# An audio tower on eight cores: layer 1's first queries and keys packed on the chip, its negated maxima transposed on TensorE, and a new table of priorities

## The chip, the cores and the metric

One Trainium2 chip, all 8 cores, one sample of the batch on each core. The time is that of the slowest core in microseconds of device time, median of several runs. The profile is one execution, read on its slowest core (core 7).

## What is computed

For each sample (128 channels, 750 time steps) the reference computes, with D = 256 and 16 heads of 16:

```python
h = tok(x)                      # exponential moving average both ways, then a projection to 750 x 256
h = h + attn0(layernorm(h))     # causal attention, q/k/v projections, softmax, output projection
h = h + moe(layernorm(h))       # layernorm again inside, top-1 of 8 experts of 64 hidden, gelu
h = h + attn1(layernorm(h))     # causal attention with rotary q and k
h = h + int8_ffn(layernorm(h))  # rounded to int8 by rows and columns, 256 x 256
```

The choice of the expert and the rounding to int8 make small errors large, so the kernel keeps scores near fp32: each query and key is split into three bf16 parts (high, middle, low) and the products that matter are summed in one bf16 matmul.

## The kernel before, in words

**Tiles.** The 750 positions are 6 blocks of 125 (`TB`), two blocks to a part (`TP` = 250), three parts. An attention head's queries and keys lie in `qp` and `kp` as 96 rows (`KROWS` = 6 strips x 16) of bf16 by 250 positions: the strips repeat high, middle and low so that one matmul over 96 rows gives six of the nine products. Rows 96 to 98 of `qp` hold the negated row maximum in three bf16 parts, against ones in `kp`, so that the scores arrive with the maximum taken off and ScalarE only has to take `Exp`.

**Stages of a layer's attention.** (1) The maxima: `max_` on TensorE (L855, L859 adds the causal mask by a matmul with `identb` for short rows) computes scores by queries into a PSUM bank, and VectorE takes the row maximum (L1434 a plain reduce, L1431 with the mask added on the way). The work goes in rounds: two of 8 heads for part 0, two of 8 for part 1, four of 4 for part 2. (2) `split_maxima` (L1452 to L1459) negates a round's maxima and splits them in three. (3) The shift: they are brought into rows 96 to 98 of `qp`. For layer 0's parts 0 and 1 (`SHIFTED_BY_PE`) TensorE transposes them into place, 8 transposes for 4 heads (L1081), and ScalarE copies 3 x 1000 elements out (`shiftpe`). For all other rounds (layer 0's part 2 and all of layer 1, 12 rounds) TensorE transposes the whole round once (L868), ScalarE copies it to `mt` and issues a DMA from its own queue (L1147, `shift`). (4) `scores` (L886): scores by keys into two PSUM banks `st`, `Exp` on ScalarE into `probs` (L1156), on the diagonal an `affine_select` on GpSimd (L1300). (5) `values` (L904) sums into `acc`, `sums` copies it out (L1101), `turn` transposes it and VectorE divides (L915, L1469, L1471).

**How queries and keys get to `qp` and `kp`.** In layer 0's part 0 it is done on the chip: `qk0` projects by positions, ScalarE and VectorE write the six strips of each head side by side into `grown` (`qk0`, `mid0`, `low0`, GpSimd's `copies`), and `pack` transposes them (L1071, 64 transposes of 125 x 96) into PSUM, from where ScalarE copies to `qp` and VectorE to `kp` (L1636). In all other parts, layer 1's part 0 among them, it goes through DRAM: TensorE transposes the rotated queries and keys `qr` (L820), ScalarE and VectorE make high, middle and low (`qk`, `mid`, `low`: L1101, L1402, L1414), `out` writes them to the DRAM tensor `spread` (L738), and `strips` reads them back in 12 DMAs of one strip each (L749). `PIECES` says in how many writes: three for each part 0, one for parts 1 and 2. Both are issued by SyncE.

**Between the attentions** each part goes through output projection `wo` (L783), layernorms, `logit`, `w1` (L954), `w2` (L965), and `qktok` (L973), layer 1's projection, whose rotation is three VectorE operations a block (L1506, L1510, L1516). These matmuls are fp32. `norm` steps are applied by VectorE or ScalarE according to `BY_VECTOR`.

**What sets the order.** `all_steps` lists the steps with their needs, `WORK` gives each step's engines and costs, and `program` runs a list scheduler over them once, before the kernel is built: at each moment the free engine takes the ready step with the longest way to the end (`way`) plus a hand-set bonus from `FIRST`. The result is a fixed instruction order for each engine (`walk`); at run time each engine waits in order. `FROM` gives earliest times to a few steps. PSUM banks go round in two rings, three banks for the search (M) and two for all else (D), in TensorE's order.

## Time and profile before

| | us |
|---|---|
| median of 3 runs (306.98 to 308.97) | 307.61 |
| the profiled execution, whole time | 306.0 |
| its span on the slowest core (core 7) | 304.0 |
| spans of the 8 cores | 298.0 to 304.0 |

The whole time is 2.0 us more than the span of the slowest core. Busy time of an engine is not its load: matmuls are pipelined, and a row such as "x8, 0.62" lasts until the last one has drained. "Idle before" is time of the engine before the row, with the instruction that ended it.

### The profile page before, as it was taken

How to read it: one execution, taken by the hardware profiler on the slowest of the kernel's cores; microseconds unless marked ns; L12 is line 12 of the kernel's file. 1: busy time of each engine (PE TensorE's matmuls, PEld its weight loads, DVE VectorE, ACT ScalarE, POOL GpSimd, SP SyncE). 2: the span in 40 equal slices, each digit the busy share in tenths (PEclk: the TensorE clock that was granted, in tenths of full speed). 3: DMA queues.
4: the chain of work that ended last, by engine and by line, in shares of the span. 5: the costliest groups of instructions: out<-in, count | busy, mean ns of one | idle time of the engine just before them, and what ended most of it. 6: DMA issues, size and time to landing. Idle time of an engine off the chain costs nothing. (4 is left out here: it accounts for less than half of the span.)

```text
span 304.0 us, 6256 instructions; the slowest of 8 cores (298.0 to 304.0 us)
## 1 busy us (share of the span) xinstructions
PE 265.1 (87%) x2276; PEld 178.9 (59%) x2276; DVE 220.3 (72%) x675; ACT 176.1 (58%) x319; POOL 62.8 (21%) x125
## 2 busy tenths in 40 slices
PE   1968998999999999999788898699698999999932
PEld 1727886666567565666467477466566565755411
DVE  4568769998979997413555993599775999897265
ACT  8648756678657555796234343556354875577811
POOL 9251003321141130321004000331011320120120
PEclk9999999999999999999959999999879999999995
DMA  5000585880000000000037026100450001000101
GB/s 173 32 0 2 167 239 124 197 304 1 2 3 1 3 3 0 4 0 0 2 101 187 17 103 159 50 0 0 154 156 4 2 1 37 0 3 1 37 0 34
DMA packets 13638, 17.48 MB, mean 58 GB/s; under 512 B 1978, under 2 KB 11432, under 8 KB 13608
## 3 DMA queue, kind: packets, MB, share of 16 engines
q1 hardware_dynamic: 13188, 16.99, 19.8%
q8 instruction: 18, 0.29, 0.4%
q10 hardware_dynamic: 420, 0.10, 0.1%
q14 instruction: 12, 0.10, 0.1%
HBM read 12.38 MB, written 4.61 MB: 56 GB/s over the span
## 5 line engine op out<-in xcount | busy, mean ns | idle before, releaser
L1156 ACT ACTIVATE probs<-st 125x500 f32<-125x500 f32 x168 | 92.0, 588 | 46.4 <-PE st L886 45.0
L1431 DVE CUSTOM_DVE_ANT_0 bank<-bank,causal 125x500 f32<-125x500 f32 (+1 forms) x128 | 76.9, 627 | 6.6 <-PE bank L855 6.3
L855 PE MATMUL bank<-kp,qp 96*125 96x250 bf16 (+1 forms) x384 | 69.7, 274 | 2.2 <-DVE mx L1431 1.1
L886 PE MATMUL st<-qp,kp 99*125 99x250 bf16 (+1 forms) x384 | 62.7, 270 | 4.3 <-ACT probs L1156 2.5
L1300 POOL TENSOR_SCALAR_AFFINE_SELECT probs<-probs 125x500 f32<-125x500 f32 x48 | 30.6, 639 | 159.7 <-ACT probs L1156 159.7
L855 PEld LDWEIGHTS bank<-kp,qp 96*125 96x125 bf16 x384 | 43.4, 138 | 23.8 <-DVE mx L1431 7.6
L904 PE MATMUL acc<-probs,va 125*17 125x250 f32 (+1 forms) x768 | 53.0, 356 | 0.7 <-ACT probs L1156 0.5
L886 PEld LDWEIGHTS st<-qp,kp 99*125 99x125 bf16 x384 | 39.4, 139 | 20.2 <-ACT probs L1156 13.6
L1434 DVE TENSOR_REDUCE mx<-bank 125x1 f32<-125x250 f32 (+2 forms) x88 | 41.6, 484 | 6.6 <-PE bank L859 4.3
L1101 ACT ACTIVATE xt<-bank 128x500 f32<-128x500 f32 (+4 forms) x24 | 13.0, 541 | 25.5 <-PE bank L775 16.2
L1393 DVE TENSOR_TENSOR res<-bank,res 125x256 f32<-125x256 f32 x20 | 8.4, 421 | 24.4 <-PE bank L966 16.5
L904 PEld LDWEIGHTS acc<-probs,va 125*17 125x17 f32 x768 | 13.7, 96 | 15.7 <-issue 8.6
L1431 DVE DVE_READ_ACCUMULATOR2_ANT mx<- 125x1 f32 x128 | 18.2, 142 | 0.0
L1281 POOL TENSOR_SCALAR veps<-mv 125x2 f32<-125x2 f32 x14 | 3.2, 227 | 58.3 <-DVE mv L1380 58.1
L795 PE MATMUL bank<-w_first,hidden 128*125 128x256 f32 x24 | 8.5, 533 | 6.7 <-DVE hidden L1334 6.7
L1101 ACT ACTIVATE qp<-bank 3x1000 bf16<-3x1000 bf16 (+1 forms) x12 | 11.7, 994 | 4.3 <-PE bank L1081 3.3
L783 PE MATMUL bank<-w_o,xt 128*125 128x256 f32 x40 | 11.9, 436 | 0.9 <-DVE rest L1402 0.7
L1101 ACT ACTIVATE os<-acc 128x250 f32<-128x250 f32 x24 | 9.2, 381 | 6.2 <-PE acc L904 6.2
L965 PE MATMUL bank<-w,hidden 128*125 128x256 f32 x48 | 11.8, 393 | 0.8 <-ACT hidden L1179 0.8
L954 PE MATMUL bank<-xt,w 128*128 128x250 f32 x48 | 12.0, 380 | 0.0
L795 PEld LDWEIGHTS bank<-w_first,hidden 128*125 128x125 f32 x24 | 6.4, 274 | 8.4 <-issue 6.7
L973 PE MATMUL bank<-w_qkv,xt 128*125 128x512 f32 x24 | 11.0, 600 | 0.0
(174 smaller groups left out, 371.0 us busy)
## 6 DMA issues: line engine op xcount, KB each, us to landing
qp<-spread SPq DMA_DIRECT2D x30, 125.0 KB, 2.9
kp<-spread SPq DMA_DIRECT2D x30, 125.0 KB, 3.0
spread<-parts SPq DMA_DIRECT2D x8, 375.0 KB, 4.0
w<-in_w SPq DMA_DIRECT2D x2, 512.0 KB, 8.9
w_qvk<-in_wqvk SPq DMA_DIRECT2D x1, 768.0 KB, 7.0
w_qkv<-in_wqkv SPq DMA_DIRECT2D x1, 768.0 KB, 10.6
spread<-parts SPq DMA_DIRECT2D x6, 125.0 KB, 3.1
w_o<-in_wo SPq DMA_DIRECT2D x2, 256.0 KB, 9.0
```

What stands on the lines that cost most here:

```text
L783: last = mm(o[0:TB, 0:D], xt[:, c, t * TB:(t + 1) * TB], weights[:, c], start=(c == 0), stop=(c == KC - 1))
L795: last = mm(o[0:TB, j * D:(j + 1) * D], way[:, t * TB:(t + 1) * TB], w_tok, start=(n == 0 and j == 0), stop=(n == 1), skip_group_check=True)
L855: last = mm(o[0:TB, j * n + k:j * n + k + w], qp[0:KROWS, p, h0 + j, i % BP * TB:(i % BP + 1) * TB], kp[layer][0:KROWS, (k0 + k) // TP, h0 ...
L886: last = mm(st[n % SBANKS][0:TB, j * nq:(j + 1) * nq], kp[layer][:, kb // BP, h, kb % BP * TB:(kb % BP + 1) * TB], qp[:, p, h, TP - nq:TP] ...
L904: last = mm(acc[32 * j:32 * j + DH + 1, a % ABANKS, TP - nq:TP], va[layer][:, kb, g * GH + j, :], probs[:, n % RING, j * nq:(j + 1) * nq], ...
L954: mm(to, w_1[:, k, m * 128:(m + 1) * 128], xt[:, k, tokens(p)], start=(k == 0), stop=False)
L965: mm(o[0:TB, 0:D], ghid[p % 2][:, m, j * TB:(j + 1) * TB], w_2[:, m, :], start=(m == 0), stop=False)
L1101: return nc.scalar.activation(o, i, ACT.Copy)
L1156: nc.scalar.activation(probs[:, chunk % RING, half * 500:(half + 1) * 500], st[n % SBANKS][0:TB, 0:500], ACT.Exp, scale=scale).then_inc(s_ ...
L1300: g.affine_select(out=o, in_=o, compare_op=ALU.is_ge, fill=0.0, base=0, pattern=[[0, GH], [1, TB]], channel_multiplier=-1).then_inc(s_mask ...
L1431: ins = v.tensor_tensor_reduce(o[0:TB, 0:n], o[0:TB, 0:n], causal[:, SPLIT * TB - n:SPLIT * TB], 1.0, NEG, ALU.add, ALU.max, to)
L1434: ins = v.tensor_reduce(to, o[0:TB, 0:nh * n].rearrange("p (h t) -> p h t", h=nh), AX.X, ALU.max)
```

## The change

Layer 1's part 0 is no longer sent through DRAM: new steps `high1`, `rest1`, `mid1`, `low1`, `copies1` write the six strips beside each other (into `grown1`, which shares the room of `parts`), and eight steps `pack1` (two blocks, two halves of the heads, queries and keys) transpose them on TensorE, 64 transposes in all. `SHIFTED_BY_PE` now holds all parts of layer 1, so only layer 0's part 2 (4 rounds) still uses the DMA. `BY_VECTOR` moves one layernorm application from VectorE to ScalarE and two the other way. The planner's costs for maxima and a few others, `LINE`, `HOP`, `FROM` and the whole table `FIRST` are new, and `FIRST` may now also hold a bonus for single steps (three-part keys), some 230 entries. Cut to its core:

```diff
--- before.py
+++ after.py
@@ -47,7 +47,7 @@
 NSTRIP = len(Q_PARTS)
 
 
-PIECES = (((0,), (1,), (2,)), ((0, 1, 2),), ((0, 1, 2),))
+PIECES = ((), ((0, 1, 2),), ((0, 1, 2),))
 KROWS = NSTRIP * DH
 SROWS = KROWS + 3
 
@@ -82,9 +82,9 @@
 SBANKS = 2
 ABANKS = 1
 BANKS = MBANKS + DBANKS
-SEARCH = ("max", "shift", "pack", "shiftpe")
-BY_VECTOR = {(0, 0), (0, 1), (0, 2), (1, 0), (2, 0), (3, 0)}
-SHIFTED_BY_PE = {(0, 0), (0, 1)}
+SEARCH = ("max", "shift", "pack", "pack1", "shiftpe")
+BY_VECTOR = {(0, 0), (0, 2), (1, 0), (1, 1), (2, 0), (3, 0), (4, 1)}
+SHIFTED_BY_PE = {(0, 0), (0, 1), (1, 0), (1, 1), (1, 2)}
 PRODUCTS = ("turn", "tok", "xt", "qk", "v", "ao", "wo", "logit", "mask", "w1", "w2", "qktok", "qt", "ffn", "bias1",
             "rhsturn", "rhsscale", "aofirst", "wofirst", "qk0")
 
@@ -136,9 +136,10 @@
 
 
 def max_work(layer, r, u):
-    _, _, together, _, n = UNITS[r][u]
-    return [("PE", together * n / 2200 + 0.06 * (together > 1)),
-            ("DVE", together * n / 960 + 0.07 + 0.9 * (u == len(UNITS[r]) - 1))]
+    i, _, together, k0, n = UNITS[r][u]
+    masked = together == 1 and k0 + n == (i + 1) * TB
+    return [("PE", n / 2300 if together == 1 else together * (n + TB) / 2250),
+            ("DVE", together * n / 960 + 0.07 + 0.06 * masked + 1.08 * (u == len(UNITS[r]) - 1))]
 
 
 
@@ -152,6 +153,8 @@
     "qk": lambda layer, w, p: [("PE", (1.7, 0.5)[layer]), ("ACT", 0.5), ("DVE", 0.6)],
     "qk0": [("PE", 1.75), ("ACT", 1.5), ("DVE", 1.0)], "mid0": [("ACT", 1.45)], "low0": [("DVE", 1.9)],
     "copies": [("POOL", 1.2)], "pack": lambda w, g: [("PE", 0.45), (("ACT", "DVE")[w], (0.9, 0.6)[w])],
+    "pack1": lambda w, half, t: [("PE", 0.45), (("ACT", "DVE")[w], (0.9, 0.6)[w])],
+    "high1": [("ACT", 1.3)], "rest1": [("DVE", 1.0)], "mid1": [("ACT", 1.65)], "low1": [("DVE", 2.1)], "copies1": [("POOL", 1.2)],
     "shiftpe": [("PE", 0.5), ("ACT", 0.9)],
     "mid": [("ACT", 0.55)], "low": [("DVE", 0.6)], "out": [("SP", 0.5)],
     "strips": lambda layer, w, p, piece: [("SP", ISSUE * len(strips_of(w, p, piece)))], "loads": [("SP", 2.0)], "loads2": [("SP", 1.5)],
@@ FIRST, FROM, LINE, HOP @@
-LINE = 2.8
-HOP = 0.1
+LINE = 3.1
+HOP = 0.05
...
-         ("wo", 1): -200, ("xt", 0): 41, "aofirst": 1, "apply": -434, "b2": -372, "bias1": 26, "copies": -758,
...
+FIRST = {("ao", 0): 391, ("ao", 0, 0): 8, ("ao", 0, 1): -51, ("ao", 0, 2): 58, ("ao", 1): 277, ("ao", 1, 0): -97,
...
-FROM = {"scan": 4.7, "prepare": 10.0, "picks": 0.0, "b2": 90.0, "bias1": 80.0, "rhs": 160.0, "w2": 30.0}
+FROM = {"scan": 4.7, "prepare": 10.0, "picks": 110.0, "b2": 90.0, "bias1": 60.0, "rhs": 170.0, "w2": 30.0}
@@ -238,7 +290,8 @@
 
     def queries_keys(layer, p, *needs):
         for w in range(2):
-            add(("qk", layer, w, p), *needs, *[("low", layer, w, p - 1)] * (p > (layer == 0)))
+            add(("qk", layer, w, p), *needs, *[("low", layer, w, p - 1)] * (p > 1),
+                *[("pack1", i, half, p - 1) for i in range(2) for half in range(2)] * (layer == 1))
         for w in range(2):
             add(("mid", layer, w, p), ("qk", layer, w, p))
             add(("low", layer, w, p), ("mid", layer, w, p))
@@ -266,13 +319,27 @@
             add(("w2", t), *[("w1", p, half) for half in range(2)])
         norm(3, p, *[("w2", t) for t in blocks_of(p)])
         for t in blocks_of(p):
-            add(("qktok", t), ("xt", 3, p), ("loads2",), *[("qk", 1, 1, p - 1)] * (p > 0))
-        queries_keys(1, p, *[("qktok", t) for t in blocks_of(p)])
+            add(("qktok", t), ("xt", 3, p), ("loads2",), *[("qk", 1, 1, p - 1)] * (p > 1), *[("low1", t - BP)] * (p == 1))
+        if p > 0:
+            queries_keys(1, p, *[("qktok", t) for t in blocks_of(p)])
+            return
+        for t in blocks_of(0):
+            add(("high1", t), ("qktok", t))
+            add(("rest1", t), ("high1", t))
+            add(("mid1", t), ("rest1", t))
+            add(("low1", t), ("mid1", t))
+            add(("copies1", t), ("high1", t))
+        for half in range(2):
+            for t in blocks_of(0):
+                for w in range(2):
+                    add(("pack1", w, half, t), ("low1", t), ("copies1", t))
+        values_of(1, 0)
 
     def attention(layer):
         for r, (p, h0, nh) in enumerate(ROUNDS):
             for u in range(len(UNITS[r])):
                 made = [("pack", w, UNITS[r][u][1] // GH) for w in range(2)] if (layer, p) == (0, 0) else \
+                    [("pack1", w, UNITS[r][u][1] * 2 // H, t) for w in range(2) for t in range(UNITS[r][u][0] + 1)] if p == 0 else \
                     [("strips", layer, w, p, len(PIECES[p]) - 1) for w in range(2)]
                 rr, last = layer * NR + r - 2, u == len(UNITS[r]) - 1
                 was = divmod(rr, NR)
@@ -387,7 +454,7 @@
     for s in reversed(needs):
         way_of(s)
     for s in needs:
-        way[s] += FIRST.get(s[0], 0.0) + FIRST.get(s[:2], 0.0)
+        way[s] += sum(FIRST.get(key, 0.0) for key in {s[0], s[:2], s[:3]})
 
     begun, ended = {s: [] for s in needs}, {}
     rings = {"M": [], "D": []}
@@ -546,7 +613,9 @@
         xh = sb("xh", [TB, NT, D])
         ao = xh
         xt = sb("xt", [128, KC, T])
-        parts = [[sb(f"parts{w}_{i}", [128, 3, KC, TP], BF16) for i in range(2)] for w in range(2)]
+        parts_room = [[sb(f"parts{w}_{i}", [128, H * KROWS], BF16) for i in range(2)] for w in range(2)]
+        parts = [[a[:, 0:3 * KC * TP].rearrange("p (q c t) -> p q c t", q=3, c=KC) for a in room] for room in parts_room]
+        grown1 = [[parts_room[w][j][0:TB].rearrange("p (h d s) -> p h d s", h=H, d=DH) for w in range(2)] for j in range(BP)]
 
         rest = sb("rest", [128, 2, KC, TP])
         qr = sb("qr", [TB, BP, 2 * D])
@@ -841,6 +915,8 @@
                 p, _, _ = ROUNDS[r]
                 if (layer, p) == (0, 0):
                     await_done(pe, *[("pack", w, UNITS[r][u][1] // GH) for w in range(2)])
+                elif p == 0:
+                    await_done(pe, *[("pack1", w, UNITS[r][u][1] * 2 // H, t) for w in range(2) for t in range(UNITS[r][u][0] + 1)])
                 elif u == 0:
 
                     pe.wait_ge(s_packed[layer][p], 2 * NSTRIP * 16)
@@ -1071,6 +1147,16 @@
                         last = nc.tensor.transpose(low_view(s)[0:KROWS, k * 128:k * 128 + TB], cols, identb[0:TB, 0:TB])
                 filled(last, s)
 
+            def pack1(s, w, half, t):
+                pe.wait_ge(s_low1, t + 1)
+                pe.wait_ge(s_copied1, t + 1)
+                take(pe, s)
+                for k in range(H // 2):
+                    h = half * (H // 2) + k
+                    cols = grown1[t][w][:, h % KC * (H // KC) + h // KC].rearrange("p d s -> p (d s)")
+                    last = nc.tensor.transpose(low_view(s)[0:KROWS, k * 128:k * 128 + TB], cols, identb[0:TB, 0:TB])
+                filled(last, s)
+
             def shiftpe(s, layer, r, half):
                 take(pe, s)
                 rr = layer * NR + r
@@ -1115,10 +1201,8 @@
 
             def copied_out(layer, w, p):
 
-                if layer * NP + p >= 3:
-                    n, was = divmod(layer * NP + p - 2, NP)
-                    for written in s_spread[n][w][was]:
-                        act.wait_ge(written, 16)
+                if layer == 1:
+                    await_done(act, *[("pack1", i, half, p - 1) for i in range(2) for half in range(2)])
 
             def qk(s, layer, w, p):
@@ -1225,13 +1309,34 @@
                     rows = low_view(s)[0:KROWS].rearrange("p (k n) -> p k n", n=128)[:, :, 0:TB]
                     consumed(copy(qp[0:KROWS, 0, g * GH:(g + 1) * GH].rearrange("p h (t n) -> p (h t) n", t=BP), rows), s)
 
+            def high1(s, t):
+                for w in range(2):
+                    for written in s_spread[0][w][NP - 1 - t]:
+                        act.wait_ge(written, 16)
+                act.wait_ge(s_qr, t + 1)
+                exact = qr[:, t, :].rearrange("p (w h d) -> p w h d", w=2, h=H).unsqueeze(4)
+                copy(grown1[t][0][:, :, :, 0:2], exact[:, 0].broadcast_to([TB, H, DH, 2]))
+                copy(grown1[t][1][:, :, :, 2:4], exact[:, 1].broadcast_to([TB, H, DH, 2])).then_inc(s_high1, 1)
+
+            def mid1(s, t):
+                act.wait_ge(s_rest1, t + 1)
+                r = qr[:, t, :].rearrange("p (w h d) -> p w h d", w=2, h=H).unsqueeze(4)
+                copy(grown1[t][0][:, :, :, 4:6], r[:, 0].broadcast_to([TB, H, DH, 2]))
+                copy(grown1[t][1][:, :, :, 1:6:4], r[:, 1].broadcast_to([TB, H, DH, 2])).then_inc(s_mid1, 1)
+
+            def pack1(s, w, half, t):
+                if w == 0:
+                    await_full(act, s)
+                    rows = low_view(s)[0:KROWS].rearrange("p (k n) -> p k n", n=128)[:, :, 0:TB]
+                    consumed(copy(qp[0:KROWS, 0, half * (H // 2):(half + 1) * (H // 2), t * TB:(t + 1) * TB], rows), s)
+
             def shiftpe(s, layer, r, half):
                 await_full(act, s)
                 p, h = ROUNDS[r][0], ROUNDS[r][1] + half * GH
                 rows = low_view(s)[KROWS:SROWS].rearrange("p (k n) -> p k n", n=128)[:, :, 0:TB]
                 consumed(copy(qp[KROWS:SROWS, p, h:h + GH].rearrange("p h (t n) -> p (h t) n", t=BP), rows), s)
 
-            walk("ACT", {"qk0": qk0, "mid0": mid0, "pack": pack, "shiftpe": shiftpe, "aofirst": aofirst, "aolast": aolast, "qtlast": qtlast, "apply": apply, "xt": lambda s, n, p: turned(s, p), "ao": lambda s, layer, p: turned(s, p), "qk": qk, "mid": mid,
+            walk("ACT", {"high1": high1, "mid1": mid1, "pack1": pack1, "qk0": qk0, "mid0": mid0, "pack": pack, "shiftpe": shiftpe, "aofirst": aofirst, "aolast": aolast, "qtlast": qtlast, "apply": apply, "xt": lambda s, n, p: turned(s, p), "ao": lambda s, layer, p: turned(s, p), "qk": qk, "mid": mid,
                   "v": v, "shift": shift, "scores": scores, "sums": sums, "mask": mask, "w1": w1,
                   "rhsturn": rhsturn, "rhsscale": rhsscale, "qt": qt})
 
@@ -1313,7 +1418,12 @@
                 g.tensor_copy(grown[:, 1, t, :, :, 4], grown[:, 1, t, :, :, 2])\
                     .then_inc(s_copied, 1)
 
-            walk("POOL", {"copies": copies, "statslast": statslast, "prepare": prepare, "picks": picks, "bias1": bias1, "stats": root, "scores": scores})
+            def copies1(s, t):
+                pool.wait_ge(s_high1, t + 1)
+                g.tensor_copy(grown1[t][0][:, :, :, 2], grown1[t][0][:, :, :, 0])
+                g.tensor_copy(grown1[t][1][:, :, :, 4], grown1[t][1][:, :, :, 2]).then_inc(s_copied1, 1)
+
+            walk("POOL", {"copies1": copies1, "copies": copies, "statslast": statslast, "prepare": prepare, "picks": picks, "bias1": bias1, "stats": root, "scores": scores})
 
@@ -1397,7 +1507,7 @@
                 dve.wait_ge(s_high[layer], made(layer, w, p))
 
                 if (layer, p) != (0, 1):
-                    before = divmod(layer * NP + p - 1, NP)
+                    before = (layer, p - 1) if p > 1 else (0, NP - 1)
                     dve.wait_ge(s_low[before[0]], made(before[0], w, before[1]))
                 consumed(v.tensor_tensor(rest[:, w].rearrange("p c t -> p (c t)"), o[:, 0:KC * TP],
                                          parts[w][(layer * NP + p) % 2][:, 0].rearrange("p c t -> p (c t)"),
@@ -1405,11 +1515,9 @@
 
             def low(s, layer, w, p):
                 dve.wait_ge(s_mid[layer], made(layer, w, p))
-                if layer * NP + p >= 3:
-
-                    n, was = divmod(layer * NP + p - 2, NP)
-                    for written in s_spread[n][w][was]:
-                        dve.wait_ge(written, 16)
+                if layer == 1:
+
+                    await_done(dve, *[("pack1", i, half, p - 1) for i in range(2) for half in range(2)])
                 to = parts[w][(layer * NP + p) % 2]
                 v.tensor_tensor(to[:, 2], rest[:, w], to[:, 1], ALU.subtract).then_inc(s_low[layer], 1)
 
@@ -1629,6 +1737,24 @@
                 v.tensor_tensor(grown[:, 0, t, :, :, 3], r[:, 0], grown[:, 0, t, :, :, 5], ALU.subtract)
                 v.tensor_tensor(grown[:, 1, t, :, :, 0], r[:, 1], grown[:, 1, t, :, :, 5], ALU.subtract).then_inc(s_low0, 1)
 
+            def rest1(s, t):
+                dve.wait_ge(s_high1, t + 1)
+                exact = qr[:, t, :].rearrange("p (w h d) -> p w h d", w=2, h=H)
+                v.tensor_tensor(exact[:, 0], exact[:, 0], grown1[t][0][:, :, :, 0], ALU.subtract)
+                v.tensor_tensor(exact[:, 1], exact[:, 1], grown1[t][1][:, :, :, 2], ALU.subtract).then_inc(s_rest1, 1)
+
+            def low1(s, t):
+                dve.wait_ge(s_mid1, t + 1)
+                r = qr[:, t, :].rearrange("p (w h d) -> p w h d", w=2, h=H)
+                v.tensor_tensor(grown1[t][0][:, :, :, 3], r[:, 0], grown1[t][0][:, :, :, 5], ALU.subtract)
+                v.tensor_tensor(grown1[t][1][:, :, :, 0], r[:, 1], grown1[t][1][:, :, :, 5], ALU.subtract).then_inc(s_low1, 1)
+
+            def pack1(s, w, half, t):
+                if w == 1:
+                    await_full(dve, s)
+                    rows = low_view(s)[0:KROWS].rearrange("p (k n) -> p k n", n=128)[:, :, 0:TB]
+                    consumed(v.tensor_copy(kp[1][0:KROWS, 0, half * (H // 2):(half + 1) * (H // 2), t * TB:(t + 1) * TB], rows), s)
+
             def pack(s, w, g):
                 if w == 1:
```

## Rows read from the trace of the kernel before

**Rows 1.** The page: busy time of TensorE, and its granted clock in 40 slices.
```profile
PE 265.1 (87%) x2276; PEld 178.9 (59%) x2276; DVE 220.3 (72%) x675; ACT 176.1 (58%) x319; POOL 62.8 (21%) x125
...
PEclk9999999999999999999959999999879999999995
```

**Rows 2.** Stretches: start:end, length, busy us, granted clock, DMA share, GB/s.
```profile
150.00:172.00 22.00, 17.64 (x73) 12.88 (x72) 14.35 (x44) 8.36 (x16) 4.02 (x12) 0.84 0.40 105
172.00:200.00 28.00, 23.69 (x192) 18.68 (x191) 19.17 (x48) 13.20 (x27) 3.79 (x8) 1.00 0.30 85
200.00:235.00 35.00, 31.17 (x260) 20.74 (x258) 27.33 (x84) 16.01 (x34) 5.10 (x9) 0.90 0.24 68
235.00:280.00 45.00, 42.88 (x441) 26.55 (x439) 41.84 (x142) 30.48 (x62) 9.08 (x18) 1.00 0.03 7
```

**Rows 3.** Spans and mean granted clock of two cores.
```profile
core 5: 298.3 us, clock 0.976
...
core 7: 304.0 us, clock 0.965
```

**Rows 4.** Order of time, VectorE and TensorE, from 150 us on: start, length, [idle before].
```profile
151.82 0.69 DVE L1516 TENSOR_TENSOR qr<-qr,xn 125x512 f32<-125x512 f32 x1
152.66 1.72 PE L820 MATMUL bank<-w_first,qr 125*128 125x125 f32 x8 [1.98 <-DVE qr L1516]
155.09 3.75 PE L783 MATMUL bank<-w_o,xt 128*125 128x256 f32 x8 [0.70 <-DVE rest L1402]
```

**Rows 5.** Order of time, the same L783 form at the full clock.
```profile
230.69 1.96 PE L783 MATMUL bank<-w_o,xt 128*125 128x256 f32 x8 [0.24 <-issue]
```

**Rows 6.** Order of time: DMA issues of layer 1's part 0, and its first maxima.
```profile
154.20 4.32 SPq L738 DMA_DIRECT2D spread<-parts  x6
...
165.73 0.58 SPq L749 DMA_DIRECT2D kp<-spread  x1
...
173.13 0.22 PE L855 MATMUL bank<-kp,qp 96*125 96x125 bf16 x1
```

**Rows 7.** Order of time: layer 0's part 0, packed on the chip, to its first maxima.
```profile
21.03 1.11 ACT L1101 ACTIVATE probs<-bank 125x512 bf16<-125x512 f32 x2 [0.60 <-PE bank L1056]
...
28.00 1.49 PE L1071 MATMUL bank<-identb,probs 125*96 125x125 bf16 x24
...
31.93 0.22 PE L855 MATMUL bank<-kp,qp 96*125 96x125 bf16 x1
```

**Rows 8.** Groups by line and form: count, busy us, mean ns, idle before.
```profile
L1101 ACT ACTIVATE qp<-bank 3x1000 bf16<-3x1000 bf16 x8 | 7.8, 993 | 3.6 <-PE bank L1081 3.3
L1101 ACT ACTIVATE qp<-bank 96x1000 bf16<-96x1000 bf16 x4 | 4.0, 995 | 0.6 <-PE bank L1071 0.6
L1101 ACT ACTIVATE probs<-xh 125x512 bf16<-125x512 f32 x4 | 3.2, 856 | 0.0
L1101 ACT ACTIVATE probs<-bank 125x512 bf16<-125x512 f32 x4 | 2.2, 619 | 2.7 <-PE bank L1056 2.7
L1414 DVE TENSOR_TENSOR parts<-rest,parts 128x500 bf16<-128x500 f32 x10 | 6.6, 673 | 0.7 <-ACT parts L1101 0.7
L1636 DVE COPY kp<-bank 96x1000 bf16<-96x1000 bf16 x4 | 2.6, 670 | 0.0
L1630 DVE TENSOR_TENSOR probs<-xh,probs 125x256 bf16<-125x256 f32 x2 | 2.3, 1158 | 0.0
L1623 DVE TENSOR_TENSOR xh<-bank,probs 125x256 f32<-125x256 f32 x2 | 1.0, 502 | 1.3 <-ACT probs L1101 1.3
```

**Rows 9.** Order of time, a round's shift in layer 1, and the clock after it.
```profile
213.15 0.73 ACTq L1147 DMA_DIRECT2D qp<-mt  x1
...
217.25 0.69 PE L886 MATMUL st<-qp,kp 99*125 99x250 bf16 x4 [1.49 <-DMA qp<-mt]
...
220.00:225.00 5.00, 5.00 (x35) 3.04 (x34) 3.57 (x11) 2.21 (x4) 0.64 (x1) 0.55 0.80 207
```

**Rows 10.** The chain that ended last: its first piece.
```profile
275.50 0.06 DVE mx L1431
```

More of the change, by code:

```diff
@@ L181 @@
         "strips": lambda layer, w, p, piece: 0.62 * len(strips_of(w, p, piece))}
-FIRST = {("ao", 0): 430, ("ao", 1): 152, ("apply", 0): -164, ("copies", 0): -259, ("max", 0): 46,
-         ("max", 1): -103, ("out", 0): 287, ("pack", 0): 116, ("pack", 1): -531, ("qk", 0): 97, ("scores", 0): 3,
-         ("scores", 1): -174, ("shift", 0): 41, ("shift", 1): 408, ("stats", 0): -345, ("stats", 1): -588,
-         ("stats", 2): -287, ("stats", 3): 176, ("stats", 4): -400, ("strips", 0): 574, ("turn", 0): -2,
-         ("turn", 1): -258, ("v", 0): -568, ("v", 1): 15, ("values", 0): 7, ("values", 1): -284, ("wo", 0): -24,
-         ("wo", 1): -200, ("xt", 0): 41, "aofirst": 1, "apply": -434, "b2": -372, "bias1": 26, "copies": -758,
-         "ffn": 195, "loads": 3, "loads2": 209, "logit": 271, "low": -91, "low0": 52, "mask": -15, "mid": 587,
-         "mid0": 86, "out": 74, "pack": 3, "picks": -289, "qk": -10, "qk0": 108, "qktok": 759, "qt": -130,
-         "quant": -128, "rhs": -205, "rhsscale": 108, "rhsturn": -646, "shift": 572, "shiftpe": 82,
-         "stats": -332, "store": 236, "strips": 192, "sums": 543, "tok": 28, "w1": -165, "w2": -88,
-         "wofirst": 219, "xt": 60}
@@ L684, in made @@
         def made(layer, w, p):
-            return 2 * (p - (layer == 0)) + w + 1
+            return 2 * (p - 1) + w + 1
         def tokens(p):
```

65 lines of the change are left out of this document (62 added, 3 removed), and 5 rows, old and new, of the table FIRST.

## The prediction

> **What bounds the kernel now.** I read the page first. TensorE is busy 87% of the span, VectorE 72%, ScalarE 58% [rows 1]: no engine is the bound alone, so the question is which one is late in which stage. The line of the granted clock has two dips below 9 ahead of the end, in the middle and after two thirds [rows 1]. Next came the stretches. From 235 to 280 us TensorE is busy 42.9 and VectorE 41.8 of 45 us: both are full, and nothing but less work helps there. From 150 to 172 us they are busy 17.6 and 14.4 of 22 us, from 172 to 200 us 23.7 and 19.2 of 28 us, and from 200 to 235 us TensorE misses 3.8 us and runs at a mean clock of 0.90 [rows 2]. The time that can be had lies there, around the change of layers, and is 4.4 + 4.3 + 3.8 = 12.5 us of TensorE's idle time, plus what the low clock costs.
>
> In order of time the first hole is layer 1's part 0. Its rotation ends at 151.8 + 0.7 us; TensorE has waited 1.98 us for it, transposes for 1.72 us, waits 0.70 us for VectorE to free the bank, and then eight fp32 matmuls of `wo` take 3.75 us [rows 4], against 1.96 us for the same form at 230.7 us [rows 5]. The granted clock of this stretch has a mean of 0.84 [rows 2]: after that hole TensorE ran for a while at 1.2 instead of 2.4 GHz. The queries and keys themselves leave at 154.2 us, the last strip is issued at 165.7 us, and the first maxima run at 173.1 us [rows 6]: 20.6 us after the rotation.
>
> A second hole is at 213 us. ScalarE issues the DMA of a round's shift at 213.15 us, with the strips of part 2 on the same DMA engines, and the scores start at 217.25 us after 1.49 us without work; the five us from 220 us on have a mean clock of 0.55 [rows 9]. The slowest core has both holes. Core 5, at a mean clock of 0.976 and not 0.965, takes 298.3 us, not 304.0 [rows 3].
>
> **The change, part by part.** The sum is made against the profiled execution, 306.0 us (span 304.0 and 2.0 around it); the median shown is 307.6, so 1.6 us more.
>
> *The hole at 150 us.* L820's transposes for part 0 go (1.72 us), and TensorE no longer waits for VectorE twice (1.98 + 0.70): `pack1` is eight steps of their own, and `wo` can go while ScalarE and VectorE split. If the clock stays up, `wo` gains 3.75 - 1.96 = 1.8 us. Together -6.2 us of TensorE's path. This is the full sum; the low end is 0, if another wait takes the same place.
>
> *The pack.* 24 transposes of this kind took 1.49 us [rows 7], 0.055 us each after the first one's latency; 64 are 3.5 us, all on TensorE's path: +3.5. On ScalarE it is 4 copies of 0.62 (`high1`), 4 of 0.86 (`mid1`) and 4 of 1.0 (`pack1`), 9.9 us; on VectorE 4 of 0.50 (`rest1`), 4 of at most 1.16 (`low1`) and 4 of 0.67, 9.3 us [rows 8]. Gone are four ScalarE copies and four VectorE operations of some 0.6 to 0.7 us each (L1414's form is 0.67 [rows 8]), 2.7 us on either. So ScalarE has 7 us more and VectorE 6.6. From 150 to 172 us ScalarE is busy 8.4 and VectorE 14.4 of 22 us [rows 2], so there is room for 13.6 and 7.6 us. I take 0; if VectorE's cover is gone, it is up to +3. Six writes and twelve strips, 18 DMAs [the first and last in rows 6], leave SyncE's queue; nothing else waited in it, so that is 0.
>
> *The first maxima.* Layer 0 shows the same chain: ScalarE's copy of the second block starts at 21.03 us, transposes at 28.00, first maxima at 31.93 us [rows 7], 10.9 us. From the end of the rotation at 152.5 us that gives 163.4 us instead of 173.1, 9.7 us earlier. What it is worth is not 9.7 us: TensorE must still go through the fp32 work of parts 1 and 2 before their maxima exist, and the maxima only fill holes. Without the 2.7 us counted above, TensorE's holes from 150 to 200 us are 1.7 + 4.3 = 6.0 us [rows 2]. From both sides: 0 (none is filled) and -9.7 (all is passed on). I take half of the holes, -3.0.
>
> *The shifts.* Twelve `shiftpe` replace eight `shift`. ScalarE: 12 copies of 0.99 [rows 8] are 11.9 us; each `shift` has 0.73 us of DMA issue [rows 9] and a small copy, some 1.0 us, 8.0 in all, so +4 us. TensorE: 96 transposes at 0.055 are +5.3 us less eight short ones. Eight of the twelve steps lie before 235 us, where TensorE has holes, four (1.8 us) in the full stretch, whose TensorE idles 2.1 us [rows 2]. Bounds 0 and +5.3; half, +2.7. In return the wait for a DMA goes: 4.1 us from issue to scores against 0.5 for eight transposes and 1.0 for the copy. On this core that is the 1.49 us hole, and the half clock after it, of which five us at 0.55 alone cost 2.2 us [rows 9]: together -3.7, I take -3.5. The low end is 0, if the clock falls elsewhere. Queued behind ScalarE's larger copy are the `Exp`s, and TensorE has only two banks for them; that is the rival below.
>
> *Priorities and planner costs.* The profile can't price them. Where nothing changes in kind (50 to 120 us) the order was already dense. 0, between -3 and +3. `BY_VECTOR` moves operations of some 0.6 us: 0.
>
> Sum: -6.2 + 3.5 - 3.0 + 2.7 - 3.5 = -6.5 us. 306.0 - 6.5 = 299.5 for a profiled execution, and with the 1.6 us between it and the median 301.1; I say 301.0.
>
> *A rule against the change.* Layer 0's pack ran in the fourth and fifth fortieths of the span, where the granted clock has its 9, full speed [rows 1, 7]. The Trainium skill, TensorE: Matmul & The Clock Gate, section Part 4: PE-mode transpose, says that transposes don't count as activity for the clock in the usual way. By this rule the added transposes could leave TensorE at half clock around 155 us; the trace of layer 0 does not bear it out, but there fp32 matmuls stood ahead of them. The sum by the row is -6.5, by the rule it is the third rival.
>
> **The rivals.**
>
> 1. *More of the head start is passed on* (0.15). All 9.7 us instead of 3.0: -6.5 - 6.7 = -13.2, 294.4 us. For it: VectorE idles 7.7 us from 150 to 172, 8.8 from 172 to 200 and 7.7 from 200 to 235 us [rows 2], so maxima of part 0 out of the way early would leave it free for parts 1 and 2. Against: TensorE's holes there are only 12.5 us, and it has 5 us more work.
>
> 2. *The gain ends in other waits* (0.15). The full stretch after 235 us starts when part 2's strips and TensorE allow, not VectorE; part 2 still goes through DRAM. Holes close in one place and open elsewhere, the clock falls as often. Then the terms of the holes (-6.2, -3.0, -3.5) shrink from 12.7 to about 7 us, against 6.2 of added work: 307 us.
>
> 3. *Half clock around the pack* (0.08). The 64 transposes take 3.5 us more, `wo` stays at 3.75 (+1.8): -1.2 in all, 306.4 us.
>
> 4. *Slower: the transposes and their copies stand in the path of the scores* (0.14). Place: TensorE's queue and, behind it, ScalarE's, from layer 1's first maxima on. 3.5 + 5.3 us of transposes, all on the path, less 1.7 for L820, and ScalarE's +4 us of copies between `Exp`s while TensorE waits with both banks full: up to +11, and -3.7 if the DMA wait still goes: +3.4 to +11, in the middle 7, 314.8 us. It decides once TensorE is full from 163 us on, so that no hole is left to take the transposes. For it: 42.9 of 45 us. Against: only 4 of the 12 steps are in that stretch.
>
> That the change does not do what it says can't be here: 18 DMAs and the L820 of part 0 must be gone.
>
> **How the numbers follow.** Forecast 0.48, rivals 0.15, 0.15, 0.08, 0.14. A measurement of this kernel can tell about 1%, 3.1 us: under 304.5 is faster, over 310.7 slower. The forecast's own range, with the priorities' 3 us each way, is 298 to 304.5; nearly all of it and rival 1 are faster: 0.62. Rivals 2 and 3 and the forecast's edge are the same: 0.25. Slower: 0.13. The range that leaves out the outer part of rivals 1 and 4 is 295.5 to 309.
>
> **What would show it.** Right: no L738 or L749 before part 1's at about 175 us; L1071-like transposes of part 0 near 158 to 163 us and L855 before 165 us; no row of 3.7 us for `wo`; TensorE's waits for `qp<-mt` gone in layer 1; the last maxima, before at 275.5 us [rows 10], at about 269 us. The clock's mean on the slowest core above 0.97. Wrong: the first maxima early but part 2's first ones no earlier than before (rival 2); `st` waiting for `Exp` behind a 3 x 1000 copy for some us in sum (rival 4); 0.110 us for each transpose of the pack (rival 3). What would undo the sum above all is another hole near 150 us.

## The result, and the profile after

| | before | changed |
|---|---|---|
| median of 4 runs each, us | 307.71 (306.98 to 308.97) | 302.88 (301.86 to 304.47) |
| the profiled execution, us | 306.0 | 302.74 |
| its span on the slowest core, us | 304.0 (core 7) | 301.0 (core 6) |

By the medians it is 4.8 us faster, inside the range that was given, where 301.0 us, 6.6 us less than 307.6, had been forecast. The ratio is 0.9875, 95% interval [0.9829, 0.992], or 3.8 us; this and all other ratios count fast runs alone, since in some executions the cores of a die are granted less clock. Measured once more on another chip (experiment 9) it is 0.9937 [0.989, 0.9985], 1.9 us.

The page of the changed kernel, its TensorE row and clock, answers to [rows 1]:

```profile
PE 266.6 (89%) x2420; PEld 184.1 (61%) x2420; DVE 226.3 (75%) x685; ACT 191.0 (63%) x329; POOL 68.4 (23%) x127
...
PEclk9999999999999999999998799989999999999975
```

The 144 added matmuls are 64 and 96 transposes, less the eight of L820 and the eight short ones. Of the two dips of the clock the second is gone, the first is still there, and a shallow one is new, at about 196 us. Spans and clock of two cores, to [rows 3]:

```profile
core 6: 301.0 us, clock 0.965
core 7: 297.7 us, clock 0.984
```

The stretches, with the columns of [rows 2]:

```profile
150.00:172.00 22.00, 17.82 (x69) 10.60 (x68) 16.46 (x30) 11.90 (x21) 9.63 (x16) 0.84 0.00 0
172.00:200.00 28.00, 26.19 (x256) 22.24 (x254) 21.79 (x60) 16.72 (x26) 3.27 (x7) 0.94 0.32 83
200.00:235.00 35.00, 33.58 (x321) 23.01 (x324) 30.08 (x96) 24.15 (x45) 6.30 (x10) 1.00 0.24 68
235.00:280.00 45.00, 44.00 (x480) 28.90 (x479) 37.62 (x130) 33.55 (x63) 8.04 (x14) 1.00 0.03 7
```

TensorE's idle time was 4.4, 4.3 and 3.8 us in the first three. It is now 4.2, 1.8 and 1.4. Nothing came of the first stretch on this core: about the same idle time, the same clock of 0.84. The gain is in the second and third, and the third has its full clock back (1.00, was 0.90). The last holds on all cores: before, the third stretch was at 0.90 on four of the eight, now it is at 1.00 on each.

The first stretch differs by core, which the slowest core alone doesn't show. Before, its clock was 0.84 or 0.92 on every core. After, it is 1.00 on six, 0.92 on core 3 and 0.84 on core 6, the slowest. Core 7, with the same columns:

```profile
150.00:172.00 22.00, 16.55 (x86) 10.36 (x84) 18.00 (x35) 12.49 (x24) 9.65 (x16) 1.00 0.00 0
```

It idles even more there (5.45 us), for its matmuls are done sooner and then wait for the same engines. The stretches are fixed times, too, and the new order has other steps in them: part 0's projection starts 3.0 us later than before (149.57 us, 146.59 before), part 1's 2.6 us earlier (166.12, 168.76 before).

Why the idle time stayed is seen in order of time, all engines, on the slowest core:

```profile
149.57 3.67 PE L1049 MATMUL bank<-w_qkv,xt 128*125 128x512 f32 x8
...
154.92 0.62 PE L849 MATMUL bank<-w_first,xn 125*128 125x125 f32 x4 [1.25 <-DVE xn L1618]
...
157.41 2.04 PE L857 MATMUL bank<-w_o,xt 128*125 128x256 f32 x4 [0.91 <-ACT xt L1187]
159.34 4.32 PE L857 MATMUL bank<-w_qkv,xt 128*125 128x256 f32 x16
...
161.32 0.99 DVE L1749 TENSOR_TENSOR parts<-qr,parts 125x256 bf16<-125x256 f32 x1
161.49 0.54 POOL L1386 TENSOR_SCALAR veps<-mv 125x2 f32<-125x2 f32 x1 [2.47 <-DVE mv L1490]
162.10 0.79 POOL L1392 TENSOR_SCALAR offset<-mv 125x2 f32<-125x2 f32 x1
162.97 1.28 POOL L1394 TENSOR_TENSOR rstd<-veps,neghalf 125x2 f32<-125x2 f32 x1
...
164.61 1.09 ACT L1194 ACTIVATE xn<-res,offset,rstd 125x256 f32<-125x256 f32 x2 [2.26 <-POOL offset L1396]
165.61 0.63 ACT L1187 ACTIVATE va<-bank 125x256 f32<-125x256 f32 x2
166.12 5.37 PE L1049 MATMUL bank<-w_qkv,xt 128*125 128x512 f32 x8 [2.02 <-ACT va L1187]
...
171.32 1.04 PE L1157 MATMUL bank<-identb,parts 125*96 125x125 bf16 x16
...
175.26 1.54 PE L1157 MATMUL bank<-identb,parts 125*96 125x125 bf16 x24
...
177.18 0.22 PE L931 MATMUL bank<-kp,qp 96*125 96x125 bf16 x1
```

The old hole of [rows 4] is gone as a row, and three others stand there: 1.25, 0.91 and 2.02 us. They are there on all eight cores, the last one 1.92 to 2.26 us long. It is read backwards. TensorE waits at 166.12 for a PSUM bank that ScalarE's copy to `va` frees; that copy stands in ScalarE's queue behind an application of the layernorm (L1194), which waited 2.26 us for GpSimd's root; and the root, which takes 0.22 + 0.22 + 0.71 + 0.19 us elsewhere, took 0.54 + 0.79 + 1.28 + 0.25, beside VectorE's `low1` (L1749). TensorE is at half clock meanwhile: four `wo` matmuls 2.04 us and the projection of part 1 5.37 us, where the same form took 3.67 at 149.57. The pack begins at 163.5 us, but its last transposes go at 175.3, behind part 1's projection. The first maxima run at 177.18 us, 4.0 us *later* than in [rows 6]. Of these, 3.0 us are the later start of part 0's projection; counted from that start the first maxima come 27.6 us behind, 26.5 before. On the other seven cores they come 25.7 to 26.0 us behind, 25.0 to 26.9 before.

A shift of layer 1, in order of time, answers to [rows 9]:

```profile
215.33 1.89 ACT L1187 ACTIVATE qp<-bank 3x1000 bf16<-3x1000 bf16 x2
...
216.38 0.65 PE L962 MATMUL st<-qp,kp 99*125 99x250 bf16 x4 [0.46 <-ACT qp L1187]
...
272.16 0.17 DVE L1554 TENSOR_TENSOR mx<-mx 125x8 f32<-125x8 f32 x1
```

Instead of 1.49 us for the DMA TensorE waits 0.46 us for the copy, and no half clock follows. The last row ends the last maxima; the same operation ran at 275.64 us before. So 3.5 us were won by then; the profiled executions differ by 3.3 us in the end. The costs, by groups of form, to [rows 8]:

```profile
L1187 ACT ACTIVATE qp<-bank 3x1000 bf16<-3x1000 bf16 x20 | 19.4, 992 | 7.0 <-PE bank L1167 6.8
L1157 PE MATMUL bank<-identb,parts 125*96 125x125 bf16 x64 | 4.4, 219 | 0.0
L1744 DVE TENSOR_TENSOR qr<-qr,parts 125x256 f32<-125x256 f32 x2 | 1.9, 940 | 0.0
```

### The profile page after: what moved, and what is told of

It is laid out like the page before. It is cut to its first block and busy times, and to the rows that moved or that the text cites. A ratio compares the mean times of both kernels' runs of the same rounds, so it can differ in the third digit from the quotient of the medians.

```text
span 301.0 us, 6560 instructions; the slowest of 8 cores (297.0 to 301.0 us)
## 1 busy us (share of the span) xinstructions
PE 266.6 (89%) x2420; PEld 184.1 (61%) x2420; DVE 226.3 (75%) x685; ACT 191.0 (63%) x329; POOL 68.4 (23%) x127
## 5 line engine op out<-in xcount | busy, mean ns | idle before, releaser
L931 PE MATMUL bank<-kp,qp 96*125 96x250 bf16 (+1 forms) x384 | 68.5, 268 | 1.2 <-ACT qp L1187 0.3
L962 PE MATMUL st<-qp,kp 99*125 99x250 bf16 (+1 forms) x384 | 60.2, 265 | 3.0 <-ACT probs L1240 2.3
L931 PEld LDWEIGHTS bank<-kp,qp 96*125 96x125 bf16 x384 | 42.7, 136 | 24.7 <-issue 11.2
L1187 ACT ACTIVATE qp<-bank 3x1000 bf16<-3x1000 bf16 (+1 forms) x28 | 27.4, 994 | 9.0 <-PE bank L1167 6.8
L1049 PE MATMUL bank<-w_qkv,xt 128*125 128x512 f32 x24 | 12.7, 679 | 2.1 <-ACT va L1187 2.0
L869 PE MATMUL bank<-w_first,hidden 128*125 128x256 f32 x24 | 7.1, 465 | 7.0 <-DVE hidden L1444 7.0
L1167 PE MATMUL bank<-identb,ms 125*3 125x125 bf16 x160 | 12.2, 227 | 0.8 <-ACT qp L1187 0.4
```

The costliest lines, as they stand in the source:

```text
L931: last = mm(o[0:TB, j * n + k:j * n + k + w], qp[0:KROWS, p, h0 + j, i % BP * TB:(i % BP + 1) * TB], kp[layer][0:KROWS, (k0 + k) // TP, h0 ...
L962: last = mm(st[n % SBANKS][0:TB, j * nq:(j + 1) * nq], kp[layer][:, kb // BP, h, kb % BP * TB:(kb % BP + 1) * TB], qp[:, p, h, TP - nq:TP] ...
L1049: last = mm(o[0:TB, :], xt[:, c, t * TB:(t + 1) * TB], w_qkv[:, c, 0:2 * D], start=(c == 0), stop=(c == KC - 1))
L1167: last = nc.tensor.transpose(low_view(s)[KROWS:SROWS, k * 128:k * 128 + TB], ms[:, rr % 2, at:3 * n:n], identb[0:TB, 0:TB])
L1187: return nc.scalar.activation(o, i, ACT.Copy)
```

## The experiments

Two questions: which part of the change gave the gain, and what kept the 6.2 us of the hole at 150 us from coming. All ratios are against the kernel before on the same chip. No kernel here leaves out a part of the computation.

### 1 and 2: the shifts exchanged in an order that stays as it is

In experiment 1 the kernel before keeps its order; each layer 1 `shift` becomes its `shiftpe` steps in the same place:

```diff
 ORDER = program()
+SHIFTED_BY_PE = {(0, 0), (0, 1), (1, 0), (1, 1), (1, 2)}
+SENT_ROUNDS = [(layer, r) for layer in range(2) for r in range(NR) if (layer, ROUNDS[r][0]) not in SHIFTED_BY_PE]
+for _e in ("PE", "ACT"):
+    ORDER[_e] = [n for s in ORDER[_e] for n in (was_shifted(s[1], s[2]) if s[0] == "shift" else [s])]
```

> The kernel before with its instruction order kept; only layer 1's eight shifts by DMA are replaced, at their places, by the twelve shiftpe steps. Theory A (the DMA wait and the clock fall behind it cost the slowest core its extra time): -1 to -4 us, 303.5 to 306.5, no wait of TensorE for qp<-mt near 215 us, and a mean clock over 0.97 on the slowest core. Theory B (96 transposes and twelve 1 us copies stand in the path of the scores): +2 to +7 us, 309.5 to 314.5. A middle result within 1 us says that the two cancel.

In experiment 2 the changed kernel keeps its order, and layer 1's shifts go back to one transpose and a DMA, in the place of the first `shiftpe`:

```diff
 ORDER = program()
+SHIFTED_BY_PE = {(0, 0), (0, 1)}
+SENT_ROUNDS = [(layer, r) for layer in range(2) for r in range(NR) if (layer, ROUNDS[r][0]) not in SHIFTED_BY_PE]
+for _e in ("PE", "ACT"):
+    ORDER[_e] = [("shift", *s[1:3]) if s[0] == "shiftpe" and s[1] == 1 else s for s in ORDER[_e]
+                 if not (s[0] == "shiftpe" and s[1] == 1 and s[3] == 1)]
```

> The changed kernel with its instruction order kept; only layer 1's shifts go back to one transpose and one DMA a round, at the first shiftpe's place. Theory A (the DMA-free shift is what gained): +3 to +6 us on the changed kernel's 302.9, so 306 to 309, with a hole of 1.5 us or more at TensorE near 214 us. Theory B (the order of the steps gained): within 1.5 us of 302.9.

Experiment 1: 1.0108 [1.0067, 1.0149], 3.3 us slower where A had a gain; B's range holds it. Its stretches, on its slowest core:

```profile
172.00:200.00 28.00, 24.09 (x194) 18.98 (x194) 16.94 (x39) 13.97 (x24) 2.71 (x7) 0.95 0.31 84
200.00:235.00 35.00, 31.73 (x290) 21.82 (x289) 26.99 (x83) 21.58 (x40) 6.18 (x10) 0.94 0.24 67
```

No wait for a DMA is left, but TensorE's holes (3.9 and 3.3 us) are: as I read it, the scores still come where the order put them to meet the DMA, and the transposes and copies are added to that. Experiment 2: 1.0203 [1.0155, 1.0251], 312.92 us, some 10 us above the changed kernel (measured on another chip): B's equality is out, and it is more than A's 3 to 6. Its waits between 172 and 290 us (sum, times, longest), and one stretch:

```profile
PEld st L968 <- DMA qp<-mt: 8.8, 6, 3.8
...
PE st L968 <- DMA qp<-mt: 7.6, 4, 3.6
```

```profile
200.00:235.00 35.00, 29.80 (x240) 19.89 (x238) 26.14 (x78) 17.91 (x38) 5.68 (x9) 0.88 0.24 68
```

An order planned for a short shift puts the scores close behind it, and a DMA there costs its latency (7.6 us) and the clock. Each theory holds in one order and fails in the other. So the worth of a shift on TensorE can't be had without a new order, nor read from the kernel before by its one visible wait.

### 5 and 10: the shifts alone, with the order planned anew

```diff
-SHIFTED_BY_PE = {(0, 0), (0, 1)}
+SHIFTED_BY_PE = {(0, 0), (0, 1), (1, 0), (1, 1), (1, 2)}
```

One line; the planner, with its old costs and old priorities, makes the order.

> The kernel before with all of layer 1's shifts by TensorE, the order planned anew with the old priorities and costs. If the shifts alone carry the gain: 303 to 305 us. If they need the new order: 306.5 us or more.

> The kernel before with only layer 1's shifts by TensorE and the order planned anew with the old priorities, once more. Theory A (the shifts and the order that a faster shift allows are the whole gain; the pack and the new priorities add nothing): its ratio lies within 0.4% of the changed kernel's beside it. Theory B (the pack gains as well, as I forecast with -3 us at its own stage): it is 1% or more above it.

Experiment 5: 0.9845 [0.9779, 0.9911]; 10, the same kernel beside the changed one: 0.9864 [0.9818, 0.991]. Its stretches:

```profile
150.00:172.00 22.00, 17.64 (x72) 12.59 (x70) 14.35 (x44) 8.34 (x16) 4.02 (x12) 0.84 0.47 105
172.00:200.00 28.00, 25.61 (x226) 20.82 (x226) 20.69 (x54) 17.01 (x30) 3.79 (x8) 1.00 0.34 84
200.00:235.00 35.00, 33.52 (x322) 22.75 (x321) 29.86 (x93) 24.04 (x45) 8.50 (x15) 1.00 0.25 68
```

The first is that of before, hole and all; in the third TensorE's busy time and clock are those of the changed kernel within 0.1 us. The last maxima, in order of time, end in the same place too (272.16 there):

```profile
272.19 0.17 DVE L1446 TENSOR_TENSOR mx<-mx 125x8 f32<-125x8 f32 x1
```

So the shifts and an order planned for them give all that the whole change gives. Beside each other on one chip, the changed kernel stands at 0.9937 (experiment 9) and this line at 0.9864, 0.7% lower. Neither theory of experiment 10 had that: A wanted the two within 0.4%, B wanted the line 1% or more higher. That the whole change is worse than this one line is not shown: the intervals of 9 and 10 overlap.

### 6, 7 and 8: structure and table crossed

Experiment 6: the structure of before with the new costs, `BY_VECTOR` and priorities. Experiment 7: the changed kernel with `SHIFTED_BY_PE = {(0, 0), (0, 1)}` and an order planned anew. Experiment 8: the changed structure with the old costs, `BY_VECTOR` and priorities, thus no bonus for its new steps.

> The kernel before, part 0 through DRAM and shifts by DMA as they were, with the changed kernel's priorities, planner costs and layernorm assignment. If the priorities carry the gain by themselves: 304 us or less. If they are fitted to the changed steps: slower than before, 308 to 316 us.

> The changed kernel with layer 1's shifts by DMA again, the order planned anew with the new priorities. If the shift is worth what I gave it net (0.8 us): 303 to 304.5. If it is worth more here, because the priorities were fitted to it: 307 us or more.

> The changed kernel (pack of layer 1's part 0 and shifts by TensorE) with the old priorities, planner costs and layernorm assignment; the new steps have no bonus. If the structure carries the gain: 301 to 304 us. If the order does: 307 us or more, and the first maxima of layer 1 not at 177 us but near 165 us.

| structure | old table | new table |
|---|---|---|
| as before | 1 | 1.0367 [1.0298, 1.0436] |
| shifts | 0.9845 [0.9779, 0.9911] | |
| pack | | 1.0405 [1.0315, 1.0494] |
| pack and shifts | 1.0286 [1.0182, 1.0389] | 0.9875 [0.9829, 0.992] |

The new table costs 3.7 and 4.1% in the two other structures that were tried, and the old one 2.9% in the changed structure, whose new steps it doesn't know. The first is more than the 308 to 316 us that had been expected (319.13). So the new table is no gain of its own. But a table isn't bound to one structure: the old one, made for the kernel before, gives the best ratio of all with the shifts added. What the pack is worth with a table of its own and without the shifts, and the new table with the shifts alone, wasn't tried; it stays open.

Experiment 7 also warns against one plan taken alone. It has the DMA in an order planned anew and comes at 1.0405; experiment 2 has the DMA in the order as it was and comes at 1.0203. A plan is one sample of what a table gives. So of the gain of experiment 5 a part may be the luck of its order; other tables weren't tried with it.

In experiment 8 TensorE waits for VectorE's parts of the pack, in order of time:

```profile
167.02 1.08 PE L1107 MATMUL bank<-identb,parts 125*96 125x125 bf16 x16 [1.58 <-DVE parts L1700]
...
175.26 0.22 PE L881 MATMUL bank<-kp,qp 96*125 96x125 bf16 x1
```

The first maxima had been expected near 165 us; they come at 175.3.

### 3 and 4: the hole at 164 us

Experiment 3 lets ScalarE free the bank first: the application goes behind the copies.

```diff
 ORDER = program()
+_act = ORDER["ACT"]
+_act.remove(("apply", 1, 2))
+_act.insert(_act.index(("v", 1, 3)) + 1, ("apply", 1, 2))
```

> The changed kernel with one swap in ScalarE's order: the layernorm application of layer 0's part 2 (apply 1 2) goes behind the two copies of values (v 1 2, v 1 3) that free TensorE's banks. Theory A (TensorE's 2.0 us hole at 164 us and the half clock after it, 5.37 instead of 3.67 us for the projection, delay all that follows): -2 to -3.7 us, 299 to 301. Theory B (what follows waits for other things, part 2's strips or VectorE): the hole goes, the time stays within 1 us of 302.9.

Experiment 4 takes `low1` away from GpSimd's root, behind the next layernorm, and moves the first pack step with it (part 1's rotation then waits for `low1`, since both use `qr`):

```diff
+_move("DVE", [("low1", 0), ("low1", 1)], ("stats", 2, 2))
+_move("PE", [("pack1", 0, 0, 0)], ("qktok", 3))
+_move("ACT", [("pack1", 0, 0, 0)], ("apply", 2, 2))
```

> The changed kernel with low1 moved behind stats 2 2 on VectorE, and pack1 0 0 0 behind the projection on TensorE and behind apply 2 2 on ScalarE; all work is kept. Theory A (GpSimd's four small operations took 3.1 instead of 1.6 us at 161.5 us because VectorE's low1, with both inputs in SBUF, ran beside them): they take 0.22, 0.22, 0.71 and 0.19 us again, apply 1 2 starts 1.4 us earlier and TensorE's hole at 164 us shrinks to 0.6 us or less; the time falls by 1 to 3 us. Theory B (GpSimd's times have nothing to do with VectorE's operation): the four stay at 0.54, 0.79, 1.28, 0.25 us.

Experiment 3: 0.9838 [0.9786, 0.9891], 300.89 us. Its first stretch, and TensorE in order of time:

```profile
150.00:172.00 22.00, 17.73 (x95) 11.35 (x93) 19.25 (x38) 13.50 (x24) 9.97 (x16) 1.00 0.00 0
```

```profile
165.02 3.65 PE L1052 MATMUL bank<-w_qkv,xt 128*125 128x512 f32 x8
...
171.70 1.04 PE L1012 MATMUL bank<-misc,xt 128*125 128x8 f32 x8 [1.22 <-ACT xt L1190]
...
173.54 2.53 PE L1160 MATMUL bank<-identb,parts 125*96 125x125 bf16 x24
...
176.91 0.31 PE L934 MATMUL bank<-kp,qp 96*125 96x125 bf16 x1
```

No wait, full clock, 3.65 us: counted from the start of part 0's projection (151.19 us here), part 1's comes 13.8 us behind it, not 16.6. But the next hole, 1.22 us, opens at 170.5, and the 24 last transposes run at half clock (2.53 us for 1.54). Of 2.8 us the first maxima keep 1.9 (25.7 behind, not 27.6). And this holds against the changed kernel's slowest core only: on its other seven the first maxima are 25.7 to 26.0 us behind already. In experiment 3 the late transposes take 2.53 to 2.71 us on six cores, whose first maxima come 25.7 to 25.9 us behind; on cores 1 and 6 they take 1.54 and 1.53, and the first maxima come 24.6 behind. Experiment 11 repeats it: late transposes of 2.48 to 2.73 us on seven cores, 1.53 on one. So the swap closes the hole on all cores, but brings a fall of the clock to most of them, where in the changed kernel six of eight had none in these stretches.

Experiment 4: 0.9888 [0.9839, 0.9937], no change against the changed kernel. GpSimd and TensorE in order of time:

```profile
158.57 5.92 PE L869 MATMUL bank<-w_qkv,xt 128*125 128x256 f32 x16
161.32 0.72 POOL L1406 TENSOR_TENSOR rstd<-veps,neghalf 125x2 f32<-125x2 f32 x1
164.33 3.60 PE L1061 MATMUL bank<-w_qkv,xt 128*125 128x512 f32 x8
166.38 1.27 POOL L1406 TENSOR_TENSOR rstd<-veps,neghalf 125x2 f32<-125x2 f32 x1
```

The root at 161.3 is fast again, as theory A had it, and the root that now stands beside `low1`, at 166.4, is the slow one. The 2.02 us hole is gone from this core, but only because the half clock lasted longer and TensorE came late (16 matmuls in 5.92 us, not 4.32). On cores 0 to 2, where the same 16 took 3.72 us, a hole of 1.26 us is left of 2.25, more than A's 0.6. The first maxima came at 177.17 us, 28.4 behind the start of part 0's projection, and 26.2 behind on cores 0 to 2: the time that A expected did not come.

### 9, 11 and 12: once more, side by side, and GpSimd's copies moved

Experiment 9 is the changed kernel again, 11 is experiment 3 again. Experiment 12 is experiment 4 with GpSimd's copies (`copies1`) moved as well:

```diff
+_move("POOL", [("copies1", 0), ("copies1", 1)], ("stats", 2, 2))
```

> The changed kernel once more, to stand beside the next two on one chip: 0.983 to 0.992 of the kernel before.

> The changed kernel with ScalarE's two copies of values ahead of apply 1 2, once more. If the hole at 164 us held up the rest: 0.7% or more below the changed kernel beside it (2 us). If what follows waits for other things: within 0.3%.

> The changed kernel with low1 moved as in a_lowlate and GpSimd's copies1 behind its part of stats 2 2, so that VectorE's rest1 runs with GpSimd idle. Theory A (rest1 takes 0.94 us and not the 0.50 of layer 0 because GpSimd copies beside it): rest1 falls to 0.5 us. Theory B (it is the form: both inputs from SBUF, where layer 0's had one in PSUM): rest1 stays at 0.94 us; then GpSimd's copies, with VectorE on other work, show whether they are slowed. The time should be 302 to 306 us, since the packs start some 8 us later.

9 gave 0.9937 [0.989, 0.9985], just above the 0.983 to 0.992 that had been expected; 11 gave 0.9891 [0.9854, 0.9927]. One over the other is 0.995 here, between the two values expected of experiment 11, and 0.996 for experiment 3 over the first measurement of the change: twice the same sign, but the intervals overlap, so it isn't shown that the swap is faster. 12 gave 1.0014 [0.9973, 1.0055]: the packs, which need the copies, come later (first maxima at 181.38 us), and the whole gain is lost: 306.52 us, where 302 to 306 had been expected. It settles the duration of `rest1`. VectorE and GpSimd of experiment 12 in order of time:

```profile
155.82 0.50 DVE L1758 TENSOR_TENSOR qr<-qr,parts 125x256 f32<-125x256 f32 x1
156.23 0.51 DVE L1759 TENSOR_TENSOR qr<-qr,parts 125x256 f32<-125x256 f32 x1
...
169.41 1.51 POOL L1436 COPY parts<-parts 125x256 bf16<-125x256 bf16 x1
```

With GpSimd idle `rest1` takes 0.50 us, what had been predicted; beside GpSimd's copies it takes 0.94.

## Why the prediction was right, and where it was wrong

The direction and the range held; 4.8 us came where 6.6 had been forecast. That the sum came so near is luck, for its terms were wrong both ways. The shifts had been given -0.8 us and gave -4.2 to -4.8. All the rest together had been given -5.7 us (-6.2, +3.5, -3.0 and 0) and gave nothing that the runs can tell: 0.9875 for the whole change against 0.9845 for the shifts alone, and on one chip 0.9937 against 0.9864.

Of the signs named, the DMAs of part 0 and the waits for `qp<-mt` are gone as said. Not seen were the first maxima before 165 us, a mean clock above 0.97 on the slowest core (0.965; 0.977 to 0.987 on the others) and the last maxima at 269 us (272.2).

**The shifts (+2.7, -3.5): right in mechanism, too small.** Together they stood for -0.8 us; experiments 5 and 10 measured -4.8 us (1.55% of 309.21) and -4.2 us (1.36% of 306.65) for them with a planned order. The wait for a DMA and the half clock behind it went, as said, and TensorE's holes from 172 to 235 us went from 8.1 to 3.9 us (experiment 5). What the working missed is that one hole of 1.49 us is not the price of a latency. The likely reason, argued and not measured, is that the planner had kept the scores away from the DMA everywhere, and with a short step it can put other work there. Experiment 1 shows the price without that, +3.3 us, and experiment 2 the price of the DMA in the other order, +10 us. The added transposes seem to cost less than +2.7, since holes took them: in the changed kernel TensorE is busy 2.5 and 2.4 us more in the stretches from 172 and from 200 us, in no more time.

**The hole at 150 us (-6.2): failed.** "TensorE no longer waits for VectorE twice" and "`wo` gains 1.8 us" did not come. The waits are 1.25, 0.91 and 2.02 us now; on the slowest core four of the eight `wo` matmuls still run at half clock, and the stretch's idle time and clock are about those of before. On six of the eight cores the clock half of the term did come, all eight `wo` matmuls in 1.13 + 1.10 us; but the waits are there on every core, and the first maxima, 25.7 us behind part 0's projection on these six, come no earlier than before (25.0 to 26.9). Before, too, the half clock met `wo` on some cores only: on cores 1, 2 and 5 `wo` took 1.96 us, and part 1's projection 5.2 to 5.4 instead of 3.7. The step named what would undo the sum, "another hole near 150 us", and gave the low end 0; on the slowest core 0 it was. What stood there next in line was not a copy of the pack but ScalarE's order, with GpSimd's slow root ahead of it. Experiments 3 and 4 close the 2.02 us hole or shorten it in two ways, and each time another hole or the half clock takes most of it. By this the stretch is bound by a chain over four engines (VectorE's rotation and statistics, GpSimd's root, ScalarE's application and copies, TensorE), not by one wait.

**The first maxima 9.7 us earlier (-3.0): failed in its premise.** They come 4.0 us later, 3.0 of them because part 0's projection starts later. Layer 0's chain of 10.9 us [rows 7] took for granted that the pack goes as soon as it can; the order puts part 1's projection ahead of 56 of the 64 transposes. That they were late and the kernel still faster shows how little the first maxima decide here.

**The pack (+3.5, and 0 on ScalarE and VectorE): size right.** 24 transposes took 1.54 us, 16 took 1.04; the five rows of all 64 are 4.4 us for the 3.5 of the sum, since each lasts until its last one has drained. `rest1` had been priced at 0.50 us and took 0.94, four times, 1.8 us more of VectorE, between 155 and 159 us where the prediction had its cover. By the slowed root the pack's VectorE work also had a cost outside its own rows, which the working did not have.

**Priorities (0, from -3 to +3): 0 can't be told alone.** The new table in the old structure costs 3.7%; with its own structure the total is no better than old table and shifts. What was priced has no value apart from the structure that the table orders.

**The rivals.** Rival 1 is out, for there was no head start. Rival 2 had its mechanism, holes that close here and open there, right for the terms at 150 us; its sum of 307 us did not come, since the shifts gave more. Rival 4 is out: between 172 and 290 us TensorE's two rows of waits for `Exp` are 7.4 and 1.6 us after, 9.8 and 2.5 before. Rival 3, half clock for the pack, is not in the changed kernel: its 24 transposes ran in 0.064 us each, at 1.00 of the clock from 175 us on, and took 1.53 or 1.54 us on all eight cores. But in experiments 3, 4 and 12 the same 24 took 2.53, 2.72 and 2.73 us, 0.105 to 0.114 each, the five us around them at a mean clock of 0.50 to 0.87. Transposes alone don't bring it about, since before them full speed held through 24 others in 1.49 us (experiment 4) after fp32 matmuls, and since in experiment 3 two cores ran the same 24 in the same order at full speed. The Trainium skill, TensorE: Matmul & The Clock Gate, section Part 4: PE-mode transpose, says that transposes don't count as activity for the clock in the usual way. The falls in experiments 3, 4 and 12 agree with it as well as with the holes ahead of them (1.22 us in experiment 3, 0.97 and 1.05 on the two cores without a fall; 0.30 to 0.70 in 4); no run here tells the two apart.

The gain in the tail was partly given back: the last `values` end 4.7 us earlier (284.5, not 289.15 us), the span only 3.0 us. The final chain takes 16.5 instead of 14.85 us, with a mean clock from 280 us on of 0.75, 0.84 before. Why isn't tried here.

## What to carry to other kernels

In a kernel whose order is planned, the latency of a step is paid in the order, not only in the waits that the profile shows: price a shorter step by planning anew with that one change, with more than one table if you can, and neither by the one visible wait nor in the old order. A hole that several engines' chain ends in is no term of a sum until the next link is named: read the releaser's own queue backwards (bank, copy, application, root) before counting it as gained. Look at all cores before you explain a stretch by the slowest: a fall of the clock can be that core's alone. When a large change brings a small gain, try its smallest line alone; here one line did all of it.
